# Moving a threshold search ahead of the expert tiles of an audio tower kernel, and its scatters to tile 2

**Profiler page.** How to read it: one execution, slowest core, us unless ns; L and a number is a source line. 1 busy time by engine, 2 the same in 40 slices (tenths; PEclk the granted TensorE clock), 3 DMA queues, 4 the chain that set the end, 5 groups by cost and what they waited for, 6 DMA issues and landing times. The chain is left out here.

```text
span 2566.6 us, 55324 instructions
## 1 busy us (share of the span) xinstructions
PE 2329.6 (91%) x16020; PEld 1314.0 (51%) x16021; DVE 1691.0 (66%) x4204; ACT 1440.5 (56%) x2688; POOL 211.1 (8%) x243
## 2 busy tenths in 40 slices
PE   2999999999999999999999999999999866489998
PEld 1444444444444444444444444444444444378998
DVE  2677777777777777777777777777777755354222
ACT  1566666666666666666666666666666532134444
POOL 2000000000000000000000000000000002213444
PEclk9999999999999999999999999999999977589999
DMA  5000000000000000000000000000000102345764
GB/s 131 19 18 17 17 17 17 17 17 17 17 17 17 17 17 17 17 17 17 17 18 18 19 19 18 18 27 20 17 17 0 38 1 98 97 135 174 206 204 129
DMA packets 86633, 111.28 MB, mean 43 GB/s; under 512 B 32794, under 2 KB 75397, under 8 KB 86464
## 3 DMA queue, kind: packets, MB, share of 16 engines
q1 hardware_dynamic: 78688, 97.60, 13.4%
q0 software_dynamic: 7904, 13.17, 1.5%
HBM read 71.84 MB, written 44.07 MB: 45 GB/s over the span
## 5 line engine op out<-in xcount | busy, mean ns | idle before, releaser
L1502 PE MATMUL ps_y<-pool 128*128 128x500 f32 x1816 | 910.0, 604 | 7.6 <-DVE pool L1066 5.6
L848 ACT ACTIVATE pool<-pool,aff_sb 128x500 f32<-128x500 f32 (+2 forms) x557 | 428.9, 770 | 266.2 <-DVE pool L1087 264.9
L838 ACT ACTIVATE pool<-pool 128x500 f32<-128x500 f32 (+2 forms) x592 | 338.5, 572 | 342.3 <-DVE pool L1074 249.3
L1087 DVE TENSOR_TENSOR pool<-pool,ps_r 128x500 f32<-128x500 f32 (+2 forms) x592 | 359.6, 607 | 168.9 <-PE ps_r L1579 161.1
L1074 DVE TENSOR_TENSOR pool<-ps_y,pool 128x500 f32<-128x500 f32 x454 | 307.5, 677 | 215.8 <-PE ps_y L1502 175.6
L1502 PE MATMUL ps_c<-pool 128*128 128x500 f32 (+2 forms) x1004 | 417.2, 520 | 13.1 <-ACT pool L832 3.6
L1502 PEld LDWEIGHTS ps_y<-pool 128*128 128x128 f32 x1816 | 296.1, 191 | 233.2 <-issue 143.1
L1579 PEld LDWEIGHTS ps_r<-parts,select_sb 128*128 128x128 bf16 x2368 | 150.6, 99 | 331.5 <-issue 230.4
L1066 DVE TENSOR_TENSOR pool<-pool 128x500 f32<-128x500 f32 x454 | 286.3, 672 | 12.8 <-ACT pool L816 12.8
L1579 PE MATMUL ps_r<-parts,select_sb 128*128 128x125 bf16 (+2 forms) x2368 | 220.0, 214 | 81.4 <-DVE pool L1087 72.6
L1502 PEld LDWEIGHTS ps_c<-pool 128*128 128x128 f32 x1004 | 171.5, 195 | 143.9 <-issue 88.6
(11 more groups left out here) (245 smaller groups left out, 2893.6 us busy)
## 6 DMA issues: line engine op xcount, KB each, us to landing
pool<-in_w SPq DMA_DIRECT2D x62, 579.0 KB, 3.8
xc_dram<-rows SPq DMA_DIRECT2D x128, 193.0 KB, 3.0
pool<-in_xt SPq DMA_DIRECT2D x480, 19.5 KB
pool<-xc_dram SPq DMA_DIRECT2D x34, 193.0 KB
pool<-in_w SPq DMA_DIRECT2D x8, 576.0 KB, 7.9
xu_dram<-rows SPq DMA_DIRECT2D x14, 194.0 KB, 5.5
pool<-xu_dram SPq DMA_DIRECT2D x28, 97.0 KB
pool<-xc_dram SPq DMA_DIRECT2D x34, 64.0 KB
```

The lines of the kernel that those rows point to most:

```text
L838: nc.scalar.activation(sq[:, k % 2, 0:n], ycp[:, k % YCOPIES, 0:n], ACT.Square).then_inc(sq_done, 1)
L848: nc.scalar.activation(dst, src, ACT.Identity if layer == 7 else ACT.Gelu, bias=aff_sb[:, 1, layer:layer + 1], scale=aff_sb[:, 0, layer:la ...
L1087: nc.vector.tensor_tensor(nrm[:, k % 2, 0:n], ycp[:, k % YCOPIES, 0:n], ps_r[:, 0:n], ALU.mult).then_inc(norm_done, 1)
L1502: return mm(wide(bank), w, rows, start=start, stop=stop)
```

**Timings so far.**

- median of 3 runs: 2567.92 us (2567.24 to 2569.8)
- profiled execution, its own time: 2568.53 us
- its span in the trace: 2566.6 us
- TensorE busy: 2329.6 us (91%)
- VectorE busy: 1691.0 us (66%)
- ScalarE busy: 1440.5 us (56%)
- GpSimd busy: 211.1 us (8%)
- mean granted TensorE clock: 0.964

**Reference program.**

```python
capacity = int(CAP_FACTOR * N / EC)                      # 992
pc = softmax(h @ Wsc + bsc); pmax_c = max(pc); route_c = argmax(pc)
dropped = _drop_mask(route_c, pmax_c, capacity)          # rank of the token in its expert >= capacity
common = _expert_mix(h, route_c, W1c, b1c, W2c, b2c, EC) * scale_c
pu = softmax(h @ Wsu + bsu); route_u = argmax(pu)
unique = _expert_mix(h, route_u, W1u, b1u, W2u, b2u, EU) * scale_u
out = common + dropped[:, None] * unique
# _ffn(x, W1, b1, W2, b2) = gelu(x @ W1 + b1) @ W2 + b2, 192 -> 768 -> 192
```

**Change tried.** The 14 rounds, the ties, their ranks and the dropped masks (`ties`, `tie_ranks`, `dropped`) stand ahead of the first expert tile, on VectorE and on TensorE. The list of the unique tiles and of the tokens' rows goes from pair 7 to pair 0, and the scatters begin at tile 2. What is computed stays the same.

```diff
-        PLACED_AT = 15
+        PLACED_AT = 2
@@ vector engine
             count_above(0)
+            with dve.Fori(0, ROUNDS) as b:
+                next_bits(b)
+            steps[0] += ROUNDS * PER + 2
+            ties()
+            tie_ranks()
+            dropped()
             channel_major(0, 0)
             channel_major(1, 1)
...
-            def with_bits(g):
-                two_tiles(g, lambda: next_bits(3 * g), lambda: next_bits(3 * g + 1), lambda: next_bits(3 * g + 2))
-            with_bits(0)
-            with dve.Fori(0, ROUNDS // 3 - 1) as g:
-                with_bits(g + 1)
-            two_tiles(4, lambda: next_bits(12), lambda: next_bits(13))
-            steps[0] += ROUNDS * PER + 2
-            two_tiles(5, ties)
-            two_tiles(6, tie_ranks, dropped)
-            two_tiles(7, unique_tiles, lambda: tile_experts(1), token_rows)
-            with dve.Fori(0, half - 10) as g:
-                two_tiles(g + 8)
+            two_tiles(0, unique_tiles, lambda: tile_experts(1), token_rows)
+            with dve.Fori(0, half - 3) as g:
+                two_tiles(g + 1)
@@ tensor engine
+            with pe.Fori(0, ROUNDS) as b:
+                count_bit(b)
+            count_ties()
             transpose(0, 0, 0)
             up(0, 0, 0)
...
-            with pe.Fori(0, ROUNDS // 3) as g:
-                two_tiles(g, lambda: count_bit(3 * g), lambda: count_bit(3 * g + 1), lambda: count_bit(3 * g + 2))
-            two_tiles(4, lambda: count_bit(12), lambda: count_bit(13))
-            two_tiles(5)
-            two_tiles(6, count_ties)
-            two_tiles(7, lambda: count_masks(ROUNDS + 3))
-            with pe.Fori(0, half - 9) as g:
-                two_tiles(g + 8)
+            two_tiles(0, lambda: count_masks(ROUNDS + 3))
+            with pe.Fori(0, half - 2) as g:
+                two_tiles(g + 1)
```

**Estimate beforehand.** TensorE was taken to bound the freely running expert tiles, 9.06 us a pair. Tile 0's later start, +40 us, less 27.3 us given back made +12.7 us, 2580.6 us; predicted 2581 us, range 2574 to 2588.

**After the run.** Run time went up by 0.59%.

The changed kernel takes 2581.98 us (median of 6 runs, 2579.0 to 2582.98) against 2565.77 us before in the same comparison; the ratio is 1.0059, with a 95% interval of 1.0047 to 1.0071. By the ratio it is slower by 0.6%, about 15 us. The 2567.92 us given ahead of the change is the median of the first three of these six runs of the kernel before. The span of its profiled execution is 2580.2 us, 13.6 us more than before.

A forecast was written before the change was run, and what follows sets the result against it.

The forecast's parts named there:

- A round takes 2.65 us: Search ahead of tile 0: one round, reduction to reduction, takes 2.65 us; at 0.50 clock each count some 0.2 us more.
- 37.1 + 2.8 us: Search ahead of tile 0: fourteen rounds make 37.1 us, plus 2 to 3 us in all if TensorE's clock stays at 0.50.
- Ties, ranks and masks take 8.6 us: Ahead of tile 0: 9.3 us of stretch, less about 2 us tile work, plus about 1.3 us comparisons, estimated 8.6 us.
- a delay of 42.4 us where 40 had been forecast: Tile 0's channel copy was to come at about 2270 instead of 2229.96, +40 us, with only 7.7 us of wait hidden.
- What is given back is 27.3 us: First eight pairs: excess of 34.4 us over free ones, less 7.1 us of list work moving to the first pair.
- The scatters' place counts for nothing: Scatters over eleven tiles: GpSimd stays as busy as before, only earlier, so nothing was counted for them.
- the sum: Whole kernel: +40 us lost ahead of tile 0, 27.3 us given back, giving +12.7 us, 2580.6 us.
- the two terms of the sum: The +40 us delay of tile 0's channel copy and the 27.3 us given back in the first eight pairs.
- The strongest way to the other side: Tiles 0 to 2 and scatters: some 40 us come back, ending at 2566 us; chances 0.03 faster, 0.06 within 0.2%.

**Why the prediction was right.**

The forecast was 2581 us, slower by some 13 us, and the changed kernel took 2581.98 us; the span grew by 13.6 us. The forecast started from 2567.92 us, where six runs of the kernel before have a median of 2565.77 us, so the slowdown by the runs is 15 us (ratio 1.0059 [1.0047, 1.0071]), some 2 us more than forecast, and that the absolute time came within 1 us of the forecast is in part luck. The main cause is the one forecast: the 14 rounds of the search and its ties, put ahead of tile 0, hold every tile back by 41.4 us in the trace, while the rounds interleaved with the tiles had cost their pairs much less. Two runs price a round in each place. With 7 of the 14 rounds left out of the changed kernel, the way from the search's first reduction to tile 0's channel copy, VectorE's first work for the expert tiles, shrank from 49.73 to 29.79 us, 2.85 us a round, and the time fell by 19 us. With 9 of the 14 left out of the kernel before, the five pairs of tiles that hold the search shrank from 67.2 to 49.5 us, 1.96 us a round, and the time fell by 21 us, with an interval of 17 to 25. Those nine are the dearer ones: over a free pair's 9.06 us the five pairs have 21.9 us for all fourteen rounds, 1.6 us a round. The ties, ranks and masks took 9.8 us in front, where their two pairs between the tiles (9.59 and 13.88 us) had 5.4 us over free ones; no run moved them alone. All that the front place hides is the wait of 7.75 us in which VectorE stood idle for tile 0's data anyway.

Point by point:

- *A round takes 2.65 us, and 0.2 us more if TensorE stays at half its clock.* It did stay there: a window of 50 us over the search shows a granted clock of 0.50 of full, which is the lower of the two levels, 1.2 GHz, and each count took 0.60 us where it takes 0.39 us at the full 2.4 GHz. Fourteen rounds took 39.95 us; 37.1 + 2.8 us had been forecast. With two idle products of 512 columns behind each count TensorE was granted 0.95 of its clock over the search, a round took 2.65 us, and the copy came 2.2 us sooner after the first reduction, which is the part of the loss that the clock has by this run. The two levels, and the rise behind more work, agree with what the Trainium skill, "TensorE: Matmul & The Clock Gate", Part 1, says, that the gate has two rates and goes by how busy the engine has been.
- *Ties, ranks and masks take 8.6 us, and somewhat more at the low clock.* From the first instruction of the ties to the copy they took 9.3 us, 0.7 us above the 8.6. The copy came at 2272.32 us instead of about 2270, a delay of 42.4 us where 40 had been forecast; 0.93 us of that came from the stages ahead of the search, so the move itself made 41.4 us.
- *What is given back is 27.3 us, all of it in the first eight pairs.* They gave back 25.9 us, as the scatters' 2.3 us of excess moved into pairs 1 to 6; ten later pairs gave back 3.15 us, 1.8 us of it the excess that the scatters had had there. The lists' pair lost 6.2 us against a free one, where it had lost 7.1 us.
- *The scatters' place counts for nothing.* With the scatters and the lists put back to tile 15 and pair 7 the kernel took 2579.6 us, ratio 1.0047 [1.003, 1.0063], not to be told from the changed kernel's 1.0059 [1.0047, 1.0071]. The traces show an excess of 1.8 to 3.0 us in the six pairs with the scatters, wherever they lie. GpSimd has four indirect DMAs for a tile then, each 0.97 us and 0.30 us apart, 5.1 us for a tile that TensorE does in 4.5 us. It doesn't set the pace all the same: a pair would take 10.2 us, and in the changed kernel these six take 9.2 to 9.8 us. What makes their excess no run shows. The lists moved together with the scatters, so this run doesn't price them apart.
- *Four stretches were not in the sum.* The search begins 0.93 us later; from tile 0's copy to pair 0 it takes 14.05 instead of 15.45 us; pairs 8 to 17 take 3.15 us less; and the stretch behind pair 17 takes 1.69 us more. In the second, the wait for tile 2's tokens fell from 2.56 to 0.48 us. The last may be no effect of the change: the kernel before with nine rounds left out had 119.86 us there, as the changed kernel has 120.12, against 118.43 us. Together the four make -1.9 us, against 2.8 us that the two terms of the sum left out (41.4 instead of 40 us lost, 25.9 instead of 27.3 given back). That they offset each other is luck.
- *The strongest way to the other side: some 40 us come back, as the interleaved waits also hold the clock down in tiles 0 to 2 and delay the scatters.* It didn't happen: behind tile 0's copy the changed kernel gained 25.9 + 3.15 + 1.4 - 1.7 = 28.8 us in all. What the waits do to the clock is in the pairs' excess already.

Why an interleaved round costs less can be read in the kernel before. This is TensorE's timeline at the end of pair 2: a count that it waits for, and then the down-products of tile 6.

```profile
2281.80 0.39 PE L1700 MATMUL ps_a<-trial,ones_pp 128*128 128x12 f32 x2 [1.69 <-DVE trial L1311]
...
2283.10 4.20 PE L1738 MATMUL ps_r<-pool 128*128 x12 [0.64 <-issue]
```

And the same place at the end of pair 0:

```profile
2254.37 0.39 PE L1700 MATMUL ps_a<-trial,ones_pp 128*128 128x12 f32 x2 [1.14 <-DVE trial L1311]
...
2255.67 2.21 PE L1738 MATMUL ps_r<-pool 128*128 x12 [0.65 <-issue]
```

Of the three rounds in such a pair TensorE waits for one only, 1.69 us; for the others VectorE's chain (2.65 us less the 0.48 us of the count, 2.2 us) lies under products of the tiles. The wait, a gap of 0.64 us, three counts of about 0.39 us and 2.1 us of clock (the down-products take 4.20 us where they take 2.12 us in a free pair) make nearly all of the 5.75 us by which pair 2 exceeds 9.06 us. Pair 0 has three rounds too; its wait is 1.14 us, its down-products take 2.21 us, and its excess is 3.25 us, 2.5 us less: 0.55 us of it is the wait and 2.0 us the clock. That split is read from the trace, and no run separated the clock's part of it. Ahead of tile 0 a round has nothing to lie under, and it costs its whole chain.

In the changed kernel a round of 2.85 us is a chain of parts of which each waits for the one ahead: five VectorE instructions on at most 12 columns, about 0.17 us each and 1.02 us with the gaps between them, two on 384 columns, 0.56 and 0.55 us, and 0.69 us in which VectorE waits for TensorE's count. The Trainium skill, "VectorE: DVE Perf Modes", "The TRN2 errata — SBUF-src ops pay a fixed extra latency per instruction", gives (N + 151) / 0.96 ns for a float32 tensor_tensor add on N columns, as measured at 512 and 2048. An estimate from it is 0.17 us for 12 columns and 0.56 us for 384; in the trace the TENSOR_TENSOR instructions on 12 and on 384 columns took 0.17 and 0.56 us, so it agrees on both.

**What to carry to other kernels.**

Here a serial chain between two engines cost its full length, 2.85 us a round, where nothing ran beside it, and where it was spread over steady work only its exposed waits, its counts and what the waits took from the clock, 1.6 to 2.0 us a round. So before such a chain is moved to the front, compare its length (one round times the rounds) with the excess over a free step that the trace shows in the steps which hold it, and credit the front only with the wait that is already there. Time an isolated round at the clock that TensorE will have when it has little else to do.

**What the runs showed of the hardware that was not expected.**

- Small counts alone didn't raise TensorE's clock: with 0.60 us of counts in every 2.85 us it was granted 0.50 over the 50 us.
- Idle products to raise the clock must fit the gap. Three of 512 columns behind each count take 2.82 us at full clock and make the round 2.80 us, which loses nearly all that the clock gives; two take 1.96 us, and the round is 2.65 us.
- A warm TensorE brought almost nothing ahead of pair 0. With three idle products behind each count and eight behind the ties, tile 0's up-products of 128 rows took 1.60 instead of 2.93 us, but from them to pair 0 it took 13.17 instead of 13.51 us: TensorE then waited 2.06 instead of 0.48 us for tile 2's tokens, and the down-products behind that wait ran at half the clock, 4.20 instead of 2.21 us.
